# The slots stage of layer 1: batches written out, the next batch's layer norm inside the present one, two of its passes on GpSimd, the x copies on ScalarE

## The chip, the cores and the metric

The kernel runs as one program on one core of a Trainium2 chip. The metric is the device time of one execution in microseconds (us); lower is better. A core has TensorE (PE: matmuls and transposes, which write to PSUM), VectorE (DVE), ScalarE (ACT: function tables and copies), GpSimd (POOL: elementwise, no PSUM) and SyncE (SP, here an issuer of DMAs). The engines run side by side and meet at semaphores only.

## The reference, cut to what matters

Four layers transform `x`, of 4 batches x 1024 tokens x 256 features. Each layer takes the plain layer norm `xn` of `x`, runs an attention on it and, on the same `xn`, a feed-forward part whose output gates the attention's: `x = x + s * silu(f)`. Layer 1's feed-forward is a soft mixture of 16 experts with 16 slots each, 256 slots in all:

```python
x2 = layernorm(xn) * gamma + beta                        # per token, 256 features
logits = l2norm(x2, tokens' features) @ l2norm(mu) * scale   # 1024 x 256 slots
dispatch = softmax(logits, over tokens)
combine = softmax(logits, over slots)
slots = dispatch^T @ x2                                   # 256 x 256
f = combine @ expert(slots)
```

The stage in question computes `x2`, the logits, both softmaxes (as exponentials, with the reciprocals of their sums kept aside) and `slots`. It stores `slots`, the transposed exponentials of `combine` and their reciprocals to HBM. A next stage runs the experts, a third one combines.

## The kernel before

`build_layers` (from L2696) calls one function per stage. Each stage has a block with one program for each engine, and a barrier of all engines behind it. So no work of a stage overlaps that of the next. `soft_slots_stage` (L1946) is the stage of this change. Its sizes are B = 4 batches, S = 1024 tokens as QB = 8 blocks of 128, D = 256 features as KC = 2 chunks of 128, ES = 256 slots as EC = 2 chunks.

The order within an engine is the written order; there is no planner. PSUM tiles are four banks `W`, used in turn: in each batch TensorE fills 22 of them (NB), and one counter `bank_ready` (TensorE) and one `bank_read` (VectorE) pass them on. The work of a batch, which on each engine is a turn of a `Fori` loop (two batches a turn on SP, TensorE and VectorE):

1. VectorE waits for `x`, takes mean and variance of 8 blocks (L2150, L2154), adds epsilon (L2156). ScalarE takes the root (L2109). VectorE takes the reciprocal (L2158), normalises 8 blocks into `x2` (L2160), tells SP that `x` is free, multiplies by gamma (L2163) and adds beta (L2164), each one instruction of 128x2048.
2. ScalarE squares `x2` with a running sum (L2112, eight) and takes the root (L2115). TensorE transposes `x2` into four banks (L2066), VectorE copies them to `x2T` (L2167).
3. TensorE multiplies `x2T` with `mu` (L2076) into four banks; VectorE scales them to the logits `L` (L2176) and takes the row maximum `cmax` (L2179).
4. TensorE transposes `L`, VectorE copies to `LT` (L2182) and takes `dmax` (L2184). ScalarE computes `C = exp(L - cmax)` (L2118, eight), then `exp(LT - dmax)` in place (L2122, two).
5. TensorE transposes `C`, VectorE copies to `CT` (L2188); SP stores it (L2031) with the reciprocals (L2032).
6. TensorE transposes `LT` back (L2090), VectorE copies to `DW` (L2192). TensorE computes the slots from `DW` and `x2` (L2096, 32 matmuls), VectorE scales them (L2196), SP stores them (L2034).

`x` has two buffers: the load of batch b + 2 is issued by SP (L2021) once batch b is normalised. `x2` has one buffer, read until the last slot matmul of its batch. GpSimd has nothing in this stage. In the trace the stage's tiles are called `e_...`, and `x2` appears as `e_x`, like `x`, since numbers are cut from names.

Of the kernel before, what the change touches and what calls it, by code (L numbers as in the profile page):

```python
# [19 lines left out]
ALU = mybir.AluOpType  # L20
# [3 lines left out]
P = 128  # L24
# [1921 lines left out]
def soft_slots_stage(nc, name, consts, xn, gamma, beta, mu, scale, slots, combT, comb_rinv, kept, experts):  # L1946
# [7 lines left out]
    with st.ctx:  # L1954
# [9 lines left out]
        x2 = st.sb("x2", [P, QB, D])  # L1964
# [27 lines left out]
        bank_ready = st.sem("bank_ready")  # L1992
        bank_read = st.sem("bank_read")
        musq_ready = st.sem("musq_ready")
# [15 lines left out]
        NB = 22  # L2010
# [3 lines left out]
        def _(sp):  # L2014
# [4 lines left out]
            def load(i, u):  # L2019
                for h in range(2):  # L2020
                    sp.dma_start(x[:, u, h * TT:(h + 1) * TT, :], one(xn, (i * 2 + u) * 2 + h).rearrange("c p t d -> p (c t) d"))\  # L2021
                      .then_inc(x_in[u], 16)

            def body(i, more):
                for u in range(2):
                    b = i * 2 + u
                    if more:
                        sp.wait_ge(x_used, b + 1)
                        load(i + 1, u)
                    sp.wait_ge(ct_ready, b + 1)  # L2030
                    sp.dma_start(one(combT, b).rearrange("b p e t -> p (b e) t"), CT[:]).then_inc(stored, 16)  # L2031
                    sp.dma_start(one(comb_rinv, b).rearrange("b p t -> (b p) t"), crin[:]).then_inc(stored, 16)  # L2032
                    sp.wait_ge(slot_ready, (b + 1) * EC)
                    sp.dma_start(one(slots, b).rearrange("b (e p) d -> p (b e) d", p=P), slot[:]).then_inc(stored, 16)  # L2034
# [3 lines left out]
            with sp.Fori(0, B // 2 - 1) as i:  # L2038
                body(i, True)
            body(B // 2 - 1, False)  # L2040
# [3 lines left out]
        def _(pe):  # L2044
# [7 lines left out]
            def batch(i, u):  # L2052
                b = i * 2 + u
                k = [0]

                def bank():

                    k[0] += 1
                    pe.wait_ge(bank_read, b * NB + k[0] + 1)
                    return W[(u * NB + k[0]) % 4]  # L2060

# [7 lines left out]
                for c in range(KC):  # L2069
                    transposed(x2, c)  # L2070
                pe.wait_ge(bank_read, b * NB + 1 + 4 + 4)
# [7 lines left out]
                pe.wait_ge(bank_read, b * NB + 1 + 4 + 8)  # L2079
# [12 lines left out]
                pe.wait_ge(bank_read, b * NB + 1 + 4 + 20)  # L2092
                for e in range(EC):
                    w = bank()
                    for t in range(QB):
                        last = pe.matmul(w[:, 0:D], DW[:, t, e * P:(e + 1) * P], x2[:, t, :], start=(t == 0), stop=(t == QB - 1))  # L2096
                    last.then_inc(bank_ready, 1)
                assert k[0] == NB
            with pe.Fori(0, B // 2) as i:
                for u in range(2):  # L2100
                    batch(i, u)

        @block.scalar
        def _(act):
            act.wait_ge(bank_ready, 1)
            act.activation(mun[:, 0], W[0][:, 0:ES], ACT.Sqrt).then_inc(mun_ready, 1)
            with act.Fori(0, B) as b:
                act.wait_ge(var_ready, b + 1)
                act.activation(std[:], vep[:], ACT.Sqrt).then_inc(std_ready, 1)  # L2109
                act.wait_ge(x2_ready, b + 1)  # L2110
                for t in range(QB):
                    last = act.activation(sq[:, t, :], x2[:, t, :], ACT.Square, accum_out=ssq[:, t:t + 1])  # L2112
                last.then_inc(ssq_ready, 1)
                act.wait_ge(ssq_ready, b + 1)
                act.activation(norm[:], ssq[:], ACT.Sqrt).then_inc(norm_ready, 1)  # L2115
                act.wait_ge(logits_ready, b + 1)
# [6 lines left out]
                last.then_inc(disp_ready, 1)  # L2123

        @block.vector
        def _(dve):
# [4 lines left out]

            link(dve.tensor_scalar(mun[:], mun[:], 1e-12, None, ALU.max))
            link(dve.reciprocal(mun[:], mun[:]))
            dve.tensor_tensor(mur[:], mur[:], mun[:].broadcast_to([P, KC, ES]), ALU.mult).then_inc(munit_ready, 1)
            dve.sem_inc(bank_read, 1 + 4)
            LINKS = 9

            def batch(i, u):
                b = i * 2 + u
                link = Chain(dve, dve_self, b * LINKS + 2)  # L2140
                k = [0]

                def bank():

                    k[0] += 1
                    dve.wait_ge(bank_ready, b * NB + 1 + k[0])
                    return W[(u * NB + k[0]) % 4]
                dve.wait_ge(x_in[u], (i + 1) * 32)
                for t in range(QB):
                    last = dve.bn_stats(stats[:, t, :], x[:, u, t, :])  # L2150
# [5 lines left out]
                dve.tensor_scalar(vep[:], mv[:, :, 1], 1e-5, None, ALU.add).then_inc(var_ready, 1)  # L2156
                dve.wait_ge(std_ready, b + 1)
                link(dve.reciprocal(rstd[:], std[:]))  # L2158
                for t in range(QB):
                    last = dve.tensor_scalar(x2[:, t, :], x[:, u, t, :], mv[:, t, 0:1], rstd[:, t:t + 1], ALU.subtract, ALU.mult)  # L2160
                last.then_inc(x_used, 1)
                dve.wait_ge(x_used, b + 1)
# [694 lines left out]
```

## Time and profile before

| | us |
|---|---|
| median of 3 runs | 4099.04 |
| lowest and highest of them | 4095.09, 4099.05 |
| profiled execution, its own time | 4090.73 |
| its span in the trace | 4088.9 |
| slots stage in it, first DMA issue to the next stage's first | 765.59 to 971.41 |

Busy over the whole span: TensorE 81%, VectorE 52%, ScalarE 41%, GpSimd 19%. A span is from the first to the last recorded instruction. The stage in question is some 206 us of it, 5%. Times in rows are counted from the span's start.

### The profile page before, as it was taken

The page shows a single profiled execution, that of the slowest core. Times are in us where ns is not written, and L with a number is a line of the kernel's source. Part 1 is how long each engine was busy: PE and PEld are TensorE (multiplying, and loading weights), DVE is VectorE, ACT ScalarE, POOL GpSimd, SP SyncE. Part 2 cuts the span into 40 slices and gives each one's busy share as a digit, 9 for nine tenths or more (in the row PEclk, how much of TensorE's full clock was granted, in tenths as well). Part 3 has the DMA queues.
Part 4 walks back from the last instruction along what each step waited for, and adds up shares of the span by engine and source line. Part 5 has one row for each costly group of instructions (what it writes and reads, how often), then busy time and mean ns, then how long its engine had stood idle before and what let it go on. Part 6 is the DMA issues. An engine that isn't in the chain of part 4 may idle for free. (4 is left out here: it accounts for less than half of the span.)

```text
span 4088.9 us, 64169 instructions
## 1 busy us (share of the span) xinstructions
PE 3300.9 (81%) x22952; PEld 2442.2 (60%) x22952; DVE 2118.9 (52%) x3327; ACT 1662.9 (41%) x3288; POOL 762.5 (19%) x528
## 2 busy tenths in 40 slices
PE   7897975454688888684888887992987989999999
PEld 6786864453433333473333333662776879898998
DVE  3333227663366676243676760104883237676776
ACT  4233322221156566430565663212112346566665
POOL 0011324101000000011100000004443333434333
PEclk9998987676699999895999998995998989999999
DMA  6211136615435452497354521327763131212120
GB/s 216 105 50 54 41 124 218 192 36 81 128 52 72 68 73 36 156 339 188 71 78 69 75 33 59 128 75 241 212 182 113 41 110 43 74 48 83 50 71 11
DMA packets 357820, 418.73 MB, mean 102 GB/s; under 512 B 95246, under 2 KB 282449, under 8 KB 355041
## 3 DMA queue, kind: packets, MB, share of 16 engines
q1 hardware_dynamic: 348192, 391.94, 35.5%
q10 hardware_dynamic: 6272, 15.21, 2.7%
q0 software_dynamic: 3072, 7.83, 0.7%
q8 instruction: 175, 2.87, 0.3%
q14 instruction: 109, 0.89, 0.1%
HBM read 231.90 MB, written 174.11 MB: 99 GB/s over the span
## 5 line engine op out<-in xcount | busy, mean ns | idle before, releaser
L1677 DVE TENSOR_REDUCE a_pm<-a_SC 128x2 f32<-128x1024 f32 (+3 forms) x640 | 694.4, 1116 | 312.2 <-PE a_SC L1528 200.9
L1641 ACT ACTIVATE a_pT<-a_ST 128x512 f32<-128x512 f32 (+2 forms) x1280 | 642.1, 555 | 422.1 <-PE a_ST L1569 269.5
L1560 PE MATMUL a_ST<-t_qs,t_ks 64*128 64x512 f32 (+3 forms) x1536 | 298.3, 409 | 113.7 <-ACT a_pT L1641 100.5
L1528 PE MATMUL a_SC<-t_ks,t_qs 64*128 64x512 f32 (+3 forms) x1536 | 322.9, 445 | 60.1 <-DVE a_pm L1677 36.0
L1583 PE MATMUL a_OT<-a_pT,a_vp 128*32 128x512 f32 (+3 forms) x3072 | 345.1, 519 | 30.3 <-ACT a_osb L1646 21.7
L1528 PEld LDWEIGHTS a_SC<-t_ks,t_qs 64*128 64x128 f32 x1536 | 146.2, 201 | 319.2 <-DVE a_pm L1677 171.7
L316 PE MATMUL n_R<-n_xs,n_w 128*128 128x512 f32 x1152 | 294.3, 411 | 7.1 <-DVE n_xs L435 7.1
L1151 DVE TENSOR_TENSOR a_pT<-a_T,a_pT 128x512 fp32r<-128x512 f32 (+3 forms) x384 | 202.1, 554 | 180.0 <-ACT a_pT L1101 178.8
L1010 PE MATMUL a_SC<-a_kp,a_qp 128*128 128x512 f32 (+3 forms) x1152 | 276.3, 367 | 18.9 <-DVE a_kp L1179 11.9
L1101 ACT CAST a_pT<-a_T 128x512 fp32r<-128x512 f32 (+3 forms) x384 | 172.2, 484 | 281.9 <-PE a_T L1023 281.9
L1039 PE MATMUL a_O<-a_pT,a_vp 128*128 128x256 f32 (+1 forms) x1920 | 284.1, 289 | 0.3 <-DVE a_oT L1161 0.3
L1560 PEld LDWEIGHTS a_ST<-t_qs,t_ks 64*128 64x128 f32 x1536 | 148.8, 192 | 200.8 <-ACT a_pT L1641 178.4
L316 PEld LDWEIGHTS n_R<-n_xs,n_w 128*128 128x128 f32 x1152 | 223.4, 198 | 54.3 <-DVE n_xs L435 8.4
L1039 PEld LDWEIGHTS a_O<-a_pT,a_vp 128*128 128x128 f32 x1920 | 247.8, 193 | 1.8 <-DVE a_oT L1161 0.5
L1010 PEld LDWEIGHTS a_SC<-a_kp,a_qp 128*128 128x128 f32 x1152 | 191.2, 193 | 39.1 <-DVE a_kp L1179 12.1
L1884 DVE TENSOR_TENSOR f_h<-f_U,f_sg 128x512 f32<-128x512 f32 x96 | 66.3, 691 | 270.0 <-ACT f_sg L1851 270.0
L548 POOL TENSOR_TENSOR n_fin<-n_tc,n_ts 128x1024 f32<-128x1024 f32 x64 | 165.0, 2583 | 202.6 <-DVE n_ts L447 193.3
L1492 POOL COPY a_vp<-a_vin 128x512 f32<-128x512 f32 x32 | 19.6, 614 | 960.0 <-PE a_OT L1583 954.2
L1138 DVE TENSOR_REDUCE a_nmax<-a_SC 128x1 f32<-128x128 f32 (+7 forms) x256 | 192.0, 750 | 7.9 <-PE a_SC L1013 7.3
L1091 ACT ACTIVATE a_prob<-a_SC,a_nmax 128x128 f32<-128x128 f32 (+7 forms) x256 | 193.5, 756 | 0.0
L1918 POOL TENSOR_TENSOR f_h<-f_h 128x512 fp32r<-128x512 f32 x96 | 123.1, 1288 | 374.5 <-ACT f_h L1843 374.5
L1812 PE MATMUL f_G<-f_x,f_wg 128*128 128x512 f32 x576 | 150.2, 397 | 50.7 <-DVEq L1905 47.6
(249 smaller groups left out, 5779.7 us busy)
## 6 DMA issues: line engine op xcount, KB each, us to landing
t_qs<-q_parts SPq DMA_DIRECT2D x144, 128.0 KB, 5.7
t_ks<-k_parts SPq DMA_DIRECT2D x144, 128.0 KB, 6.2
r_w<-in_re_w SPq DMA_DIRECT2D x16, 1024.0 KB, 8.4
q<-n_fin SPq DMA_DIRECT2D x64, 256.0 KB, 3.3
a_raw<-q SPq DMA_DIRECT2D x32, 512.0 KB
xnT<-n_xnT SPq DMA_DIRECT2D x24, 512.0 KB, 4.9
n_g<-g SPq DMA_DIRECT2D x24, 512.0 KB, 6.6
x<-n_xnew SPq DMA_DIRECT2D x24, 512.0 KB, 5.5
```

The source lines that it names most:

```text
L316: last = pe.matmul(R[(n * PJ + j) % len(R)][:, x], wt[a][:, c, at:at + P], xs[b][:, n % 2, c, :], start=term == terms[0], stop=term == ter ...
L1010: last = pe.matmul(SC[k][:, lo:hi], qp[x][:, u % 2, h, qb * P:(qb + 1) * P], kp[y][:, u % 2, lo:hi], start=(x, y) == PAIRS[0], stop=(x, y) ...
L1039: pe.matmul(O[:, 0, a * P:W2], vp[x][:, u % 2, b, :], pT[y][:, p % 2, b, a * P:W2], start=b == 0 and (x, y) == PAIRS[0], stop=b == kbs - 1 ...
L1091: act.activation(prob[:, k, 0:nb[s] * P], SC[k][:, 0:nb[s] * P], ACT.Exp, bias=nmax[:, k:k + 1], accum_out=rsum[:, s % 8:s % 8 + 1]).then_ ...
L1101: act.copy(pT[0][:, p % 2, lo:hi, a * P:(a + 1) * P], T[m % 2][:, 0:(hi - lo) * P].rearrange("p (b q) -> p b q", q=P)).then_inc(pt_hi, 1)
L1138: dve.tensor_reduce(nmax[:, k:k + 1], SC[k][:, 0:nb[s] * P], AX, ALU.max, negate=True).then_inc(m_ready, 1)
L1151: dve.tensor_tensor(pT[1][cols], T[m % 2][:, 0:(hi - lo) * P].rearrange("p (b q) -> p b q", q=P), pT[0][cols], ALU.subtract).then_inc(pt_l ...
L1528: last = pe.matmul(bank_of(q)[:, t, x * w:(x + 1) * w], qs[rows, u, s, qb * P:(qb + 1) * P], ks[rows, u, s, lo:hi], start=x == 0, stop=not ...
L1560: last = pe.matmul(ST[m % len(ST)][:, x * w:(x + 1) * w], ks[rows, u, ss[x], kb * P:(kb + 1) * P], qs[rows, u, ss[x], lo:lo + w], start=x ...
L1583: last = pe.matmul(OT[32 * j:32 * j + 32, lo - h * HALF:HALF], vp[:, u % 2, kb, j, :], pT[:, s % NBUF, j // RT, j % RT, 0:w], start=(kb == ...
L1641: act.activation(dst, src, ACT.Exp).then_inc(e_ready, 1)
L1677: dve.tensor_reduce(dst, src, AX, ALU.max).then_inc(sc_used, 1)
```

## The change

- The four batches are written out on every engine, and semaphore waits are for constants instead of for loop registers.
- `x2` gets a second buffer, by batch parity.
- VectorE's program is cut in `statistics(b)` (step 1 up to epsilon), `normalise(b)` and `batch(b)`. `statistics(b + 1)` stands behind `dmax` of batch b and ahead of its `CT` copies; `normalise(b + 1)` stands behind the `CT` copies and ahead of the `DW` copies.
- The multiply by gamma and the add of beta are GpSimd's, as instructions of the same shape.
- The four copies to `x2T` are ScalarE's. They stand behind the squares and root of the same batch, and have a counter of their own, `x_turned`; `wait_bank` picks the counter by the bank's place in the batch.
- ScalarE's root of the variance, squares and root of the norm of batch b + 1 stand behind the exponentials of batch b.
- TensorE's order is as before. SP's is too, with the batches written out.

```diff
-        x2 = st.sb("x2", [P, QB, D])
+        x2 = st.sb("x2", [P, 2, QB, D])
-        NB = 22
+        NX, NB = 2 * KC, 22
+
+        def wait_bank(eng, g):
+
+            b, k = divmod(g - 4, NB)
+            if g < 4:
+                return
+            if k < NX:
+                eng.wait_ge(x_turned, b * NX + k + 1)
+            else:
+                eng.wait_ge(bank_read, b * (NB - NX) + k - NX + 1)
...
+            def body(b):
+                if b + 2 < B:
+                    sp.wait_ge(x_used, b + 1)
+                    load((b + 2) // 2, b % 2)
+                sp.wait_ge(ct_ready, b + 1)
+                sp.dma_start(combT[b], CT[:]).then_inc(stored, 16)
+                sp.dma_start(comb_rinv[b], crin[:]).then_inc(stored, 16)
+                sp.wait_ge(slot_ready, (b + 1) * EC)
+                sp.dma_start(slots[b].rearrange("(e p) d -> p e d", p=P), slot[:]).then_inc(stored, 16)
...
         @block.scalar
-            with act.Fori(0, B) as b:
+            def spread(b):
                 act.wait_ge(var_ready, b + 1)
                 act.activation(std[:], vep[:], ACT.Sqrt).then_inc(std_ready, 1)
+            def lengths(b):
                 act.wait_ge(x2_ready, b + 1)
                 for t in range(QB):
-                    last = act.activation(sq[:, t, :], x2[:, t, :], ACT.Square, accum_out=ssq[:, t:t + 1])
+                    last = act.activation(sq[:, t, :], x2[:, b % 2, t, :], ACT.Square, accum_out=ssq[:, t:t + 1])
                 last.then_inc(ssq_ready, 1)
                 act.wait_ge(ssq_ready, b + 1)
                 act.activation(norm[:], ssq[:], ACT.Sqrt).then_inc(norm_ready, 1)
+            spread(0)
+            lengths(0)
+            for b in range(B):
+                for c in range(KC):
+                    for h in range(2):
+                        g = b * NB + c * 2 + h
+                        act.wait_ge(bank_ready, g + 1 + 1)
+                        act.copy(x2T[:, c, h * CH:(h + 1) * CH], W[g % 4][:]).then_inc(x_turned, 1)
                 act.wait_ge(logits_ready, b + 1)
...
+                if b + 1 < B:
+                    spread(b + 1)
+                    lengths(b + 1)
         @block.vector
-                link(dve.tensor_tensor(x2[:], x2[:], gm[:].broadcast_to([P, QB, D]), ALU.mult))
-                dve.tensor_tensor(x2[:], x2[:], bt[:].broadcast_to([P, QB, D]), ALU.add).then_inc(x2_ready, 1)
-                for c in range(KC):
-                    for h in range(2):
-                        dve.tensor_copy(x2T[:, c, h * CH:(h + 1) * CH], bank()[:]).then_inc(bank_read, 1)
+                last.then_inc(normal, 1)
+                dve.wait_ge(normal, b + 1)
+                dve.sem_inc(x_used, 1)
...
                 dve.tensor_reduce(dmax[:], LT[:], AX, ALU.max, negate=True).then_inc(lt_ready, 1)
-                dve.wait_ge(stored, b * 48)
+                if b + 1 < B:
+                    statistics(b + 1)
+                if b:
+                    dve.wait_ge(stored, b * 48)
                 for e in range(EC):
                     for h in range(2):
                         dve.tensor_copy(CT[:, e, h * CH:(h + 1) * CH], bank()[:]).then_inc(bank_read, 1)
                 link(dve.reciprocal(crin[:], csum[:]))
+                dve.wait_ge(bank_read, b * (NB - NX) + 12)
                 dve.sem_inc(ct_ready, 1)
+                if b + 1 < B:
+                    normalise(b + 1)
...
+        @block.gpsimd
+        def _(pool):
+            pool.wait_ge(c_in, 96)
+            for b in range(B):
+                pool.wait_ge(normal, b + 1)
+                pool.tensor_tensor(x2[:, b % 2], x2[:, b % 2], gm[:].broadcast_to([P, QB, D]), ALU.mult).then_inc(scaled, 1)
+                pool.wait_ge(scaled, b + 1)
+                pool.tensor_tensor(x2[:, b % 2], x2[:, b % 2], bt[:].broadcast_to([P, QB, D]), ALU.add).then_inc(x2_ready, 1)
```

## Rows read from the trace of the kernel before

**Rows 1.** Page, part 1: busy us (share of the span) and instructions of each engine.

```profile
PE 3300.9 (81%) x22952; PEld 2442.2 (60%) x22952; DVE 2118.9 (52%) x3327; ACT 1662.9 (41%) x3288; POOL 762.5 (19%) x528
```

**Rows 2.** Waits from 764 to 974 us: in total, times, longest.

```profile
PE e_W L2066 <- DVE e_x L2164: 52.8, 4, 14.9
```

**Rows 3.** Timeline, batch 1 to 2: start us, us, engine, line, operation, [idle before].

```profile
872.55 0.48 DVE L2196 TENSOR_SCALAR e_slot<-e_W,e_drin 128x256 f32<-128x256 f32 x1 [2.97 <-PE e_W L2096]
...
874.07 2.71 DVE L2150 BATCH_NORM_STATS2 e_stats<-e_x 128x6 f32<-128x256 f32 x8 [1.03 <-issue]
...
877.60 0.17 DVE L2156 TENSOR_SCALAR e_vep<-e_mv 128x8 f32<-128x8 f32 x1
...
878.29 2.67 DVE L2160 TENSOR_SCALAR e_x<-e_x,e_mv,e_rstd 128x256 f32<-128x256 f32 x8
...
885.64 0.42 ACT L2112 ACTIVATE e_sq<-e_x 128x256 f32<-128x256 f32 x1 [7.63 <-DVE e_x L2164]
...
888.99 0.21 ACT L2115 ACTIVATE e_norm<-e_ssq 128x8 f32<-128x8 f32 x1
...
889.45 0.69 DVE L2167 COPY e_x2T<-e_W 128x512 f32<-128x512 f32 x1 [0.16 <-PE e_W L2066]
...
890.27 7.17 PE L2076 MATMUL e_W<-e_mu,e_x2T 128*128 128x256 f32 x32 [0.86 <-DVE e_x2T L2167]
```

**Rows 4.** Timeline: logits start of batches 0, 1, 3, and the last slot.

```profile
793.14 9.40 PE L2076 MATMUL e_W<-e_mu,e_x2T 128*128 128x256 f32 x32 [0.86 <-DVE e_x2T L2167]
...
841.38 9.18 PE L2076 MATMUL e_W<-e_mu,e_x2T 128*128 128x256 f32 x32 [0.86 <-DVE e_x2T L2167]
...
936.36 9.48 PE L2076 MATMUL e_W<-e_mu,e_x2T 128*128 128x256 f32 x32 [0.86 <-DVE e_x2T L2167]
...
967.83 0.48 DVE L2196 TENSOR_SCALAR e_slot<-e_W,e_drin 128x256 f32<-128x256 f32 x1 [2.97 <-PE e_W L2096]
```

**Rows 5.** Timeline inside batch 0, and one row of batch 2.

```profile
781.15 2.67 DVE L2160 TENSOR_SCALAR e_x<-e_x,e_mv,e_rstd 128x256 f32<-128x256 f32 x8
...
803.49 2.29 DVE L2179 TENSOR_REDUCE e_cmax<-e_L 128x8 f32<-128x2048 f32 x1
...
808.20 2.29 DVE L2184 TENSOR_REDUCE e_dmax<-e_LT 128x2 f32<-128x2048 f32 x1
...
812.92 1.28 ACT L2109 ACT_TABLE_LOAD   x1
...
814.72 2.48 DVE L2192 COPY e_DW<-e_W 128x512 f32<-128x512 f32 x4 [0.22 <-PE e_W L2090]
...
817.34 7.17 PE L2096 MATMUL e_W<-e_x,e_DW 128*128 128x256 f32 x32 [1.33 <-DVE e_DW L2192]
...
898.39 2.29 DVE L2179 TENSOR_REDUCE e_cmax<-e_L 128x8 f32<-128x2048 f32 x1
```

**Rows 6.** Groups of instructions by shape, whole kernel (count | busy us, mean ns).

```profile
L839 POOL TENSOR_TENSOR a_qp<-a_q,a_qp 128x2048 fp32r<-128x2048 f32 x3 | 13.7, 4562 | 228.3 <-ACT a_qp L744 228.3
...
L548 POOL TENSOR_TENSOR n_fin<-n_tc,n_ts 128x1024 f32<-128x1024 f32 x64 | 165.0, 2583 | 202.6 <-DVE n_ts L447 193.3 <-DMA q<-n_fin 8.5 <-DMA k<-n_fin 0.7
...
L1646 ACT COPY a_osb<-a_OT 128x512 f32<-128x512 f32 x64 | 37.9, 593 | 1.1 <-PE a_OT L1583 1.1
```

**Rows 7.** Timeline of ScalarE, an attention stage: where its table load stands.

```profile
112.79 1.90 ACT L744 CAST a_kp<-a_k 128x2048 fp32r<-128x2048 f32 x1
...
114.71 1.28 ACT L750 ACT_TABLE_LOAD   x1
```

**Rows 8.** Timeline, stage before: GpSimd beside a VectorE add.

```profile
701.79 3.25 POOL L548 TENSOR_TENSOR n_fin<-n_tc,n_ts 128x1024 f32<-128x1024 f32 x1 [5.59 <-DVE n_ts L447]
...
702.76 3.36 DVE L471 TENSOR_TENSOR n_xnew<-n_x,n_tmp 128x1024 f32<-128x1024 f32 x1
```

**Rows 9.** Stretches: bounds us, length, TensorE busy, granted clock, DMA share, GB/s.

```profile
828.00:829.00 1.00, 0.00 (x0) 0.71 0.00 0
...
889.00:890.00 1.00, 0.41 (x2) 0.57 0.00 0
...
903.00:904.00 1.00, 0.00 (x0) 0.75 0.00 0
```

More of the change, by code:

```diff
@@ L1992, in soft_slots_stage @@
         bank_ready = st.sem("bank_ready")
+        x_turned = st.sem("x_turned")
         bank_read = st.sem("bank_read")
+        mun_read = st.sem("mun_read")
+        normal = st.sem("normal")
+        scaled = st.sem("scaled")
         musq_ready = st.sem("musq_ready")
@@ L2020, in load @@
                 for h in range(2):
-                    sp.dma_start(x[:, u, h * TT:(h + 1) * TT, :], one(xn, (i * 2 + u) * 2 + h).rearrange("c p t d -> p (c t) d"))\
+                    sp.dma_start(x[:, u, h * TT:(h + 1) * TT, :], xn[(i * 2 + u) * 2 + h])\
                       .then_inc(x_in[u], 16)
[L2024 to L2034, printed above, removed]
+            def body(b):
[7 more added lines that the diff above has]
+                sp.dma_start(slots[b].rearrange("(e p) d -> p e d", p=P), slot[:]).then_inc(stored, 16)
             load(0, 0)
@@ L2050, in _, with batch @@
             pe.wait_ge(munit_ready, 1)
-            def batch(i, u):
-                b = i * 2 + u
-                k = [0]
+            pe.wait_ge(mun_read, 1)
+            def batch(b):
+                k = itertools.count(b * NB)
                 def bank():
-                    k[0] += 1
-                    pe.wait_ge(bank_read, b * NB + k[0] + 1)
-                    return W[(u * NB + k[0]) % 4]
+                    g = next(k)
+                    wait_bank(pe, g)
+                    return W[g % 4]
                 def transposed(src, e):
@@ L2095, in batch @@
                     for t in range(QB):
-                        last = pe.matmul(w[:, 0:D], DW[:, t, e * P:(e + 1) * P], x2[:, t, :], start=(t == 0), stop=(t == QB - 1))
+                        last = pe.matmul(w[:, 0:D], DW[:, t, e * P:(e + 1) * P], x2[:, b % 2, t, :], start=(t == 0), stop=(t == QB - 1))
                     last.then_inc(bank_ready, 1)
[L2098 to L2101, printed above, removed]
+                assert next(k) == (b + 1) * NB
+            for b in range(B):
+                batch(b)
         @block.scalar
@@ L2130, in _ @@
             link = Chain(dve, dve_self)
+            dve.sem_inc(mun_read, 1)
             link(dve.tensor_scalar(mun[:], mun[:], 1e-12, None, ALU.max))
@@ L2134, in _, with statistics @@
             dve.tensor_tensor(mur[:], mur[:], mun[:].broadcast_to([P, KC, ES]), ALU.mult).then_inc(munit_ready, 1)
[L2135 to L2148, printed above, removed]
+            def statistics(b):
+                dve.wait_ge(x_in[b % 2], (b // 2 + 1) * 32)
                 for t in range(QB):
-                    last = dve.bn_stats(stats[:, t, :], x[:, u, t, :])
+                    last = dve.bn_stats(stats[:, t, :], x[:, b % 2, t, :])
                 link(last)
@@ L2159, in batch, with bank @@
                 for t in range(QB):
[L2160 to L2167 removed]
+                    last = dve.tensor_scalar(x2[:, b % 2, t, :], x[:, b % 2, t, :], mv[:, t, 0:1], rstd[:, t:t + 1], ALU.subtract, ALU.mult)
+                last.then_inc(normal, 1)
+                dve.wait_ge(normal, b + 1)
+                dve.sem_inc(x_used, 1)
+            def batch(b):
+                k = itertools.count(b * NB + NX)
+                def bank():
+                    g = next(k)
+                    dve.wait_ge(bank_ready, g + 1 + 1)
+                    return W[g % 4]
                 dve.wait_ge(norm_ready, b + 1)
```

28 lines of the change are left out of this document (15 added, 13 removed).

## The prediction, made before the change was run

> **What bounds the kernel now.** I read the page's busy line first: TensorE is busy 81% of the span and GpSimd 19%, an average over stages that says nothing of this one [rows 1]. The waits of the slots stage do: TensorE stands 52.8 us in four waits for the layer norm's last VectorE add, the longest wait of the stage that recurs once a batch [rows 2]. The reader is to see a chain through all engines in which nobody works ahead. The timeline of one seam shows it: last slot scaled at 873.03 (872.55 + 0.48), 1.03 us of "issue" at the loop's return, statistics from 874.07 to 877.77, normalisation 878.29 to 880.96, the multiply by gamma and the add of beta until 885.64, then ScalarE's squares and TensorE's transposes side by side, the last x2T copy ending at 890.14 and the logits matmuls starting at 890.27 [rows 3].
>
> I measure the stage from logits start to logits start. They are at 793.14, 841.38, 890.27 and 936.36, and the last slot ends at 968.31 [rows 3, 4]. So the periods are 48.24, 48.89 and 46.09 us, and the last batch takes 31.95. The third logits block takes 7.17 us, the others 9.40, 9.18 and 9.48 [rows 3, 4]: the granted clock had risen just before the third (0.57 on average in the slice before it) [rows 9]. What follows this stage waits for all engines at a barrier, so I take each us off the last slot as a us off the kernel.
>
> **The first batch.** Nothing can be done ahead for it. Its normalisation ends at 783.82 (781.15 + 2.67) [rows 5]. Then come GpSimd's multiply and add, each 128x2048. The nearest GpSimd row of that size is 4.56 us [rows 6]; per element the 1024-wide group gives 2 x 2.58 = 5.17 (its mean), and its slow instances 2 x 3.25 = 6.5 [rows 6, 8]. No row has a broadcast second operand on GpSimd. Bounds 4.5 and 6.5, and I take 4.57, since that row has the size. Two of them with three hand-overs of 0.1 give 9.3 us, so x2 is ready at 793.15. Before, VectorE took 4.68 (880.96 to 885.64) [rows 3].
>
> ScalarE then has to finish squares and root (885.64 to 889.20, 3.56 us [rows 3]) before its four copies of x2T, as they stand behind them in its queue; before, VectorE copied beside them. A 128x512 ScalarE copy from PSUM is 0.593 us by its row [rows 6]; four overlap a little at their ends, bounds 1.9 and 2.4, I take 2.2. With 0.15 to TensorE, logits start x2 ready + 5.9, where before it was 4.63 (885.64 to 890.27). First logits: 793.15 + 5.9 = 799.05, a loss of 5.9 us. TensorE's mun_read wait is on a read long done by then: nothing.
>
> **A period after.** From logits start T, cold clock as in batch 0: the second maximum (dmax) ends at T + 17.35 (808.20 + 2.29 - 793.14) [rows 5]. Now VectorE does the next batch's statistics: 3.70 (874.07 to 877.77), to T + 21.1. ScalarE meanwhile ends its last exponential and starts its table load at 812.92, T + 19.8, done at T + 21.1, so the root costs no VectorE wait [rows 5]. Four CT copies at the 2.48 of the four DW copies [rows 5]: T + 23.6; two small reciprocals with their waits, 0.5: T + 24.1; normalisation 2.67 [rows 3]: T + 26.8. From here two paths run:
> GpSimd, 9.3 us: x2 of the next batch ready at T + 36.1, then ScalarE's 5.9: next logits at T + 42.0.
> VectorE's DW copies, 2.48, and slots, 7.17 on TensorE [rows 5]: T + 29.5 to T + 36.7, or T + 38.9 should they begin cold (I add the 2.2 of a cold logits block). The x2 transposes follow at once, and ScalarE only wants the first bank at T + 39.7. This path is hidden, by 0 to 3 us.
> So the slots of the present batch start later than they did (817.34, T + 24.2 [rows 5]), but the whole seam behind them, transposes apart, is gone.
>
> **The clock.** The chain starts at the reduce of cmax, 10.35 after T in batch 0 (803.49) and 8.12 in batch 2 (898.39): 2.23 us for the clock [rows 3 to 5]. Now TensorE waits some 13 us for x2; in the new order it has slots and transposes (9 us of work) directly ahead of the logits, and a gap of 1 to 3 us. After the slots the clock stayed up until about 828.4, 3.9 us after they ended at 824.51; after the short transposes of L it fell 3 us after work (903.5) [rows 5, 9]. I take the logits of batches 1 to 3 at full clock, periods of 42.0, 39.8 and 39.8, and 0.2 us on each for a transpose that ScalarE waits for if slots begin cold.
>
> **The sum.** 799.05 + 42.0 + 2 x 39.8 + 0.6 + a last batch of 29.74 (batch 2's from 890.27 to its slot end; by rows, 31.95 - 2.23 = 29.72, as nothing of a next batch stands in it) = 951.0, against 968.31: 17.3 us less. In the terms of the change: +5.9 first batch, -6.2, -9.1 and -6.3 the three seams, -2.2 the last logits; total -17.9, +0.6. The 1.03 us of loop return is in the second.
> Costed at nothing: the constant waits in place of register ones, the reshaped DMA patterns on SP, same bytes, and the load of batch b+2, which SP issues after x_used as before; it has a whole batch of cover, and without it would show as a wait at the statistics. ScalarE's Exp table load, which stood straight behind the root, now stands behind the copies (as in the attention stage, where two casts came first and the load after [rows 7]), hidden by the 8 to 10 us of logits; uncovered it costs 1.28. SP's queue holds the x load behind the previous slots store; x for batch 3 is asked for only in batch 2. GpSimd is otherwise idle here, its next job is after the barrier.
>
> The page "GPSIMD Engine Reference" of the Trainium skill, section 4.1, advises VectorE for elementwise work and calls GpSimd about twice as slow; the trace agrees (4.56 us a pass against 2.3, half of 4.68). Followed here, with the two passes left on VectorE, it would save 4.6 us in the first batch, but the DW copies of the others would start 4.7 us later, T + 31.4, slots would end at T + 41.3 to 43.5 and the next logits, behind transposes and a last copy (2.7), near T + 45: three times 3 us lost, a sum of 17.3 + 4.6 - 9 = 13 us less. Its section 1 lets the two engines disturb each other where VectorE reads two SBUF inputs: [rows 8] show that, 3.36 us for an add beside 3.25 on GpSimd. By it nothing is lost here, since beside GpSimd VectorE only copies and scales out of PSUM.
>
> **Rivals.**
> A. The clock does not hold: the logits run cold in all batches. Gain 17.9 - 3 x 2.23 = 11.2. For it: the fall 3 us after work in row 903. Against: the longer hold after slots.
> B. The table load comes ahead of the copies: 1.28 in each of 4 batches on the path, gain 12.2. Against: [rows 7].
> C. Slots run cold to their end: 14.3 us (twice 7.17); they end at T + 43.8, next logits need transposes and one more copy: T + 46.7, gain 17.3 - 3 x 4.7 = 3. TensorE idles for some 4 us ahead of them, since its LT transposes end about 1.5 us behind the CT copies (T + 23.6), which speaks for a cold start; against a cold end, every logits block of 9.2 to 9.5 rose on the way.
> D. The other side: GpSimd is slower than its plain rows, through the broadcast operand or VectorE beside it. Both instructions are on the path in all four batches, so each us on one costs 8. At 6.5 us each the gain is 17.3 - 8 x 1.93 = 1.9; it decides the sign from 4.57 + 17.3 / 8 = 6.7 us each, and is slower beyond 0.2% from 7.8. At 8 us: 10 us slower. For it: the missing row and the 3.25 of row 701.79; against: the add on VectorE that explains that row is not there now.
> E. The change does nothing since something else holds the seam (x not loaded, banks not free): within 5 us of before. I see no such wait in the timeline.
>
> **From the cases to numbers.** 0.2% is 8.2 us, about what a measurement tells from no change. Forecast 0.62, A 0.16, B 0.05, C 0.04, D 0.10 (half in the same band, half slower), E 0.03. Faster: 0.62 + 0.16 + 0.05 less some for sizes, 0.80; same 0.13; slower 0.07. The profiled execution took 4090.73 us, 1.8 beyond its span and 8.3 under the median of the runs, 4099.04. The sum is a difference made inside it: 4090.73 - 17.3 = 4073.4 for its like, and 4099.04 - 17.3 = 4081.7 for the median. Range 4077 to 4091: the low end is one more seam's cover and the runs' spread of 4 us, the high end holds A and B with that spread.
>
> **What would show it.** Logits starts 799, 841, 881, 921 and a last slot at 951; GpSimd rows of 4.57 us, eight of them; TensorE's wait for x2 gone in favour of a shorter one for ScalarE's x2T copy; logits blocks of 7.2 us after the first; statistics between dmax and the CT copies; x2T copies back to back straight behind the root. Wrong if the GpSimd rows pass 5.5 us, if a period stays over 45, or if the following stage does not move with the barrier.

## The result and the profile after

| | before | after |
|---|---|---|
| median of 9 runs | 4099.04 | 4074.54 |
| lowest, highest | 4085.90, 4106.81 | 4064.38, 4084.97 |
| profiled execution, its span | 4088.9 | 4083.2 |
| slots stage in it, first DMA issue to the next stage's | 205.8 | 185.1 |
| logits start to logits start, three periods | 48.2, 48.9, 46.1 | 39.6, 39.1, 39.5 |

The ratio of the runs is 0.9945, with a 95% interval of 0.9932 to 0.9958: 22.5 us less, between 17 and 28. The direction was forecast. The median of 4074.54 lies 7.2 us under the predicted 4081.7 and 2.5 us under the range's low end of 4077, so the range missed. Three runs had been known of the kernel before; nine spread over 21 us.

Two words are used below. A *seam* is the stretch from the slots of one batch to the logits of the next. A TensorE block is *cold* where its first part runs at the lower of the two granted clocks that the rows show (0.50, which is 1.2 of 2.4 GHz); the same block of 32 matmuls takes 7.17 us at the full clock and 8.6 to 10.2 us when it is cold.

The timeline of the changed kernel's first batch (start us, us, engine, line, operation, idle time before it and its releaser), which answers to [rows 3, 5]:

```profile
785.84 4.49 POOL L2236 TENSOR_TENSOR e_x<-e_x,e_gamma 128x2048 f32<-128x2048 f32 x1 [31.00 <-DVE e_x L2178]
...
790.41 4.49 POOL L2238 TENSOR_TENSOR e_x<-e_x,e_beta 128x2048 f32<-128x2048 f32 x1
...
794.94 0.42 ACT L2126 ACTIVATE e_sq<-e_x 128x256 f32<-128x256 f32 x1 [12.19 <-POOL e_x L2238]
...
795.05 3.65 PE L2078 MATMUL e_W<-e_ident,e_x 128*128 128x128 f32 x16 [19.53 <-POOL e_x L2238]
...
798.28 0.21 ACT L2129 ACTIVATE e_norm<-e_ssq 128x8 f32<-128x8 f32 x1
...
798.40 2.03 ACT L2138 COPY e_x2T<-e_W 128x512 f32<-128x512 f32 x4
...
800.48 7.17 PE L2088 MATMUL e_W<-e_mu,e_x2T 128*128 128x256 f32 x32 [1.78 <-ACT e_x2T L2138]
```

GpSimd's two passes stand one behind the other and on the path, 4.49 us each. ScalarE's squares start only when they end, its root ends at 798.49 and its four copies at 800.43, and TensorE, which has transposed since 795.05, waits 1.78 us for the copies. From the end of the normalisation (785.69) to the first logits it takes 14.8 us; it was 9.3.

The seam from batch 0 to 1, which was the 17 us from the slots' end to the next logits in [rows 3]:

```profile
822.11 2.67 DVE L2178 TENSOR_SCALAR e_x<-e_x,e_mv,e_rstd 128x256 f32<-128x256 f32 x8
...
824.86 4.51 POOL L2236 TENSOR_TENSOR e_x<-e_x,e_gamma 128x2048 f32<-128x2048 f32 x1 [29.96 <-DVE e_x L2178]
...
824.93 2.48 DVE L2219 COPY e_DW<-e_W 128x512 f32<-128x512 f32 x4
...
827.47 10.01 PE L2108 MATMUL e_W<-e_x,e_DW 128*128 128x256 f32 x32 [4.10 <-DVE e_DW L2219]
...
829.45 4.51 POOL L2238 TENSOR_TENSOR e_x<-e_x,e_beta 128x2048 f32<-128x2048 f32 x1
...
833.99 0.42 ACT L2126 ACTIVATE e_sq<-e_x 128x256 f32<-128x256 f32 x1 [14.47 <-POOL e_x L2238]
...
837.31 1.91 PE L2078 MATMUL e_W<-e_ident,e_x 128*128 128x128 f32 x16
...
837.95 2.05 ACT L2138 COPY e_x2T<-e_W 128x512 f32<-128x512 f32 x4 [0.41 <-PE e_W L2078]
...
840.05 7.17 PE L2088 MATMUL e_W<-e_mu,e_x2T 128*128 128x256 f32 x32 [0.83 <-ACT e_x2T L2138]
```

Two paths start at the normalisation's end, 824.78. GpSimd works beside the DW copies and the slots matmuls. The transposes of the next batch start 0.17 us before the last slot matmuls' recorded end, and the logits 2.1 us after the last slot is scaled, instead of 17.2 (873.03 to 890.27 in [rows 3]). ScalarE's copies start 0.41 us late, "<-PE e_W L2078": the slots, which took 10.0 us here and not 7.17, end just after GpSimd's path does. So neither path has slack to speak of in this seam. In the third it is the same (0.35 us); in the second the slots took 9.0 us, the copies waited for nothing, and GpSimd's path alone set the logits.

The waits of the whole stage in the changed kernel (in total, times, longest), beside TensorE's 52.8 us in [rows 2]:

```profile
ACT e_sq L2126 <- POOL e_x L2238: 55.6, 4, 14.5
...
ACT e_C L2141 <- DVE e_cmax L2200: 36.8, 4, 9.2
```

The wait for x2 is ScalarE's now, 55.6 us, and beside it the other engines work; TensorE waits for x2 only ahead of the first batch, in the row at 795.05.

### The profile page after: what moved, and what is told of

Its sections match the earlier page's. It is cut to its first block and busy times, and to the rows that moved or that the text cites. A ratio compares the mean times of both kernels' runs of the same rounds, so it can differ in the third digit from the quotient of the medians.

```text
span 4083.2 us, 63944 instructions
## 1 busy us (share of the span) xinstructions
PE 3312.5 (81%) x22952; PEld 2448.4 (60%) x22952; DVE 2087.9 (51%) x3303; ACT 1669.6 (41%) x3303; POOL 798.9 (20%) x536
## 5 line engine op out<-in xcount | busy, mean ns | idle before, releaser
L1561 PEld LDWEIGHTS a_ST<-t_qs,t_ks 64*128 64x128 f32 x1536 | 149.6, 193 | 205.8 <-ACT a_pT L1642 181.7
```

What stands on the lines that cost most here:

```text
L1561: last = pe.matmul(ST[m % len(ST)][:, x * w:(x + 1) * w], ks[rows, u, ss[x], kb * P:(kb + 1) * P], qs[rows, u, ss[x], lo:lo + w], start=x ...
```

## Is it the stage alone? The changed kernel and the kernel before, once more

> The changed kernel as it is, once more. In the trace the slots stage (its first DMA issue to the next stage's first) took 185.1 us against 205.8 before, 20.7 less, while the span of the profiled execution was only 5.7 us shorter and the medians lay 24.5 apart. Theory 1: the change acts in its stage alone, always by about 20.7 us, and what is above or below it is the spread of the other stages from run to run. It expects the stage at 185 us within 1, the ratio at 0.995 (20.7/4099), and other stages to differ from the profiled execution by several us either way, both signs. Theory 2: the rest of the 24.5 us is an effect of the change on later stages. It expects later stages shorter in sum by 2 to 5 us in this profile too.

> The kernel before, once more. Both theories of e1_again are told apart by it as well. Theory 1: the slots stage at 205 to 207 us again (the clock may shift it by 2), the span within 15 us of the 4088.9 us of the first, with the difference in the two narrow attention stages and the enter stages. Theory 2 (the change made later stages shorter): the later stages in sum longer than in both profiles of the changed kernel.

Measured: the changed kernel again 0.9944 (0.9923 to 0.9964), median 4069.66; its stage 185.1 us (762.50 to 947.63), the same to a tenth as before. The kernel before again: 1.0000 (0.9983 to 1.0017), its stage 205.4. What comes behind the stage took, in the profiled executions:

| | stage | all that follows it |
|---|---|---|
| before, twice | 205.8, 205.4 | 3117.5, 3124.2 |
| loops written out only | 205.2 | 3123.5 |
| changed, twice | 185.1, 185.1 | 3131.7, 3117.4 |

So the stage repeats within 0.4 us. For the changed kernel a part of that is luck: one profile had the second DMA issue on SP 1.0 us longer and its first logits at the full clock (7.17 us), the other had the short issue and cold first logits (8.64), and the two nearly cancel. A stage time of a single profile is therefore good to some 2 us, not to 0.4. The rest, whose code is the same, moves by 14 us between two executions of one kernel: the last enter stage took 296.8 us and then 287.6 in the changed kernel, 288.8 and 291.0 in the one before; the first narrow attention 591.6, 589.3 against 584.1, 586.8. That is why the span of the first profile is only 5.7 us shorter where its stage is 20.7 us shorter. Theory 2 of e1_again asked for shorter later stages in both; beside the first profile of the kernel before they were 14.2 us longer once and 0.1 shorter once, beside the second 7.5 longer and 6.8 shorter. The profiles of the seven variants e3 to e9 below have 3120.7 to 3131.2 us behind the stage, none less than the 3117.5 of the kernel before. The stage's 20.7 us is 0.9950 of the median, inside both intervals. What moves the other stages from run to run stays open. From here each experiment is read by its stage first and by its ratio second.

## Is it the writing out?

```diff
-                        act.copy(x2T[:, c, h * CH:(h + 1) * CH], W[g % 4][:]).then_inc(x_turned, 1)
+                        dve.tensor_copy(x2T[:, c, h * CH:(h + 1) * CH], W[g % 4][:]).then_inc(x_turned, 1)
...
-        def _(pool):
+                link(dve.tensor_tensor(x2[:, b % 2], x2[:, b % 2], gm[:].broadcast_to([P, QB, D]), ALU.mult))
+                dve.tensor_tensor(x2[:, b % 2], x2[:, b % 2], bt[:].broadcast_to([P, QB, D]), ALU.add).then_inc(x2_ready, 1)
...
                     dve.sem_inc(bank_read, 1)
+                if b + 1 < B:
+                    statistics(b + 1)
+                    normalise(b + 1)
```

> Only the batches written out and the waits on constants: statistics and normalisation back ahead of their batch, gamma and beta back on VectorE, x2T copies back on VectorE. Theory 1 (the chain is the cause): the stage loses no more than the 1.03 us loop return of VectorE, 204 to 205 us against 205.8, ratio 1.000. Rival (loops and register waits cost on every engine, and the gain is theirs): the stage at 190 to 200 us.

Measured: the stage 205.2 us, ratio 1.0013 (0.9996 to 1.0030). In the seam from batch 1 to 2 this kernel has the statistics 0.14 us behind the last slot (871.33 to 871.47), so the 1.03 us loop return of [rows 3] is gone:

```profile
870.85 0.48 DVE L2221 TENSOR_SCALAR e_slot<-e_W,e_drin 128x256 f32<-128x256 f32 x1 [2.90 <-PE e_W L2108]
...
871.47 2.71 DVE L2161 BATCH_NORM_STATS2 e_stats<-e_x 128x6 f32<-128x256 f32 x8
...
883.19 3.67 PE L2078 MATMUL e_W<-e_ident,e_x 128*128 128x128 f32 x16 [12.38 <-DVE e_x L2178]
...
887.64 9.36 PE L2088 MATMUL e_W<-e_mu,e_x2T 128*128 128x256 f32 x32 [0.78 <-DVE e_x2T L2191]
```

TensorE waits 12.38 us for `x2` as before, and the logits block of 9.36 us starts cold. One of the four logits blocks is at the full clock in this profile, as in both of the kernel before. The stage is 0.2 to 0.6 us shorter than theirs, though one DMA issue on SP took 0.8 us longer. The rival falls: loops and register waits are worth at most some 1.4 us here, and the gain is in the order and the placement.

## Is it the overlap, or the engines?

The three parts of the change, each undone alone in the changed kernel. First the overlap:

```diff
                 dve.tensor_reduce(dmax[:], LT[:], AX, ALU.max, negate=True).then_inc(lt_ready, 1)
-                if b + 1 < B:
-                    statistics(b + 1)
...
-                if b + 1 < B:
-                    normalise(b + 1)
...
                     dve.sem_inc(bank_read, 1)
+                if b + 1 < B:
+                    statistics(b + 1)
+                    normalise(b + 1)
```

> The changed kernel with statistics and normalisation of the next batch moved behind the slots of the present one; gamma and beta stay on GpSimd, the x2T copies on ScalarE. Theory 1: the whole gain is in the overlap, and without it GpSimd's 9 us and ScalarE's 5.5 us lie open: logits start to logits start = 29.7 to the slot end + 7.4 statistics, root, normalisation + 9.2 + 5.5 = 52 us, the stage 185 + 3 x 12.4 = 222 us (220 to 226), slower than before by 16. Rival (engine placement is what helps): about 190 to 200 us.

Measured: the stage 218.9 us, ratio 1.0044 (1.0026 to 1.0063), periods of 51.0, 51.2 and 51.4 us. Its timeline:

```profile
826.96 0.48 DVE L2219 TENSOR_SCALAR e_slot<-e_W,e_drin 128x256 f32<-128x256 f32 x1 [2.89 <-PE e_W L2108]
...
827.59 2.71 DVE L2166 BATCH_NORM_STATS2 e_stats<-e_x 128x6 f32<-128x256 f32 x8
...
834.80 4.49 POOL L2235 TENSOR_TENSOR e_x<-e_x,e_gamma 128x2048 f32<-128x2048 f32 x1 [41.90 <-DVE e_x L2178]
...
839.37 4.49 POOL L2237 TENSOR_TENSOR e_x<-e_x,e_beta 128x2048 f32<-128x2048 f32 x1
...
843.90 0.42 ACT L2126 ACTIVATE e_sq<-e_x 128x256 f32<-128x256 f32 x1 [12.12 <-POOL e_x L2237]
...
847.36 2.03 ACT L2138 COPY e_x2T<-e_W 128x512 f32<-128x512 f32 x4
...
849.44 7.17 PE L2088 MATMUL e_W<-e_mu,e_x2T 128*128 128x256 f32 x32 [1.84 <-ACT e_x2T L2138]
```

Here the bill of the new placement lies open: 16.5 us from the last slot's end (827.44) to the squares at 843.90, 5.5 more to the logits. The change without its overlap is 13 us slower than the kernel before. (The 222 us expected were 3 too many; the periods came out 0.8 us shorter each.)

Then GpSimd's passes given back to VectorE:

```diff
                 dve.wait_ge(normal, b + 1)
                 dve.sem_inc(x_used, 1)
+                link(dve.tensor_tensor(x2[:, b % 2], x2[:, b % 2], gm[:].broadcast_to([P, QB, D]), ALU.mult))
+                dve.tensor_tensor(x2[:, b % 2], x2[:, b % 2], bt[:].broadcast_to([P, QB, D]), ALU.add).then_inc(x2_ready, 1)
-        @block.gpsimd ...
```

> The changed kernel with the multiply by gamma and the add of beta back on VectorE, right behind the next batch's normalisation; the rest as changed. Theory 1 (two paths from the normalisation, and TensorE's clock follows the gap ahead of the slots): 4.5 less in the first batch (2 x 2.29 for 2 x 4.5 + 0.1), but the DW copies wait 4.6 longer, the gap ahead of the slots grows from 4 to 8.7 us so that the slots begin at the low clock (10 us), and the logits follow 2.6 behind their end: periods of 44 against 39.4, the stage at 185.1 - 4.5 + 3 x 4.7 = 195 us, ratio 0.997. Rival (GpSimd is the slow one, and VectorE would be the better place): 176 to 182 us.

Measured: the stage 194.2 us, ratio 0.9984 (0.9967 to 1.0000), periods of 44.7, 43.8 and 44.3.

```profile
820.66 2.29 DVE L2182 TENSOR_TENSOR e_x<-e_x,e_gamma 128x2048 f32<-128x2048 f32 x1
...
825.20 2.48 DVE L2221 COPY e_DW<-e_W 128x512 f32<-128x512 f32 x4
...
827.73 9.19 PE L2108 MATMUL e_W<-e_x,e_DW 128*128 128x256 f32 x32 [8.41 <-DVE e_DW L2221]
...
839.50 7.17 PE L2088 MATMUL e_W<-e_mu,e_x2T 128*128 128x256 f32 x32 [0.83 <-ACT e_x2T L2138]
```

The DW copies start behind the passes, TensorE waits 8.41 us for them, and the logits follow the slots. In this order GpSimd, at twice the price a pass, is worth 9 us, where the prediction had worked out 4 (17.3 less 13). The first logits took 8.6 us here as in e1_again, so the clock has no part in these 9. The Trainium skill ("GPSIMD Engine Reference", section 4.1) advises VectorE for elementwise work, with GpSimd about twice as slow for operations with two inputs. On that price the trace agrees (4.5 us a pass against 2.29); followed in this stage, the advice costs the 9 us, though it shortens the first batch by 4.5.

Then ScalarE's copies given back to VectorE:

```diff
-                        act.wait_ge(bank_ready, g + 1 + 1)
-                        act.copy(x2T[:, c, h * CH:(h + 1) * CH], W[g % 4][:]).then_inc(x_turned, 1)
+                        dve.wait_ge(bank_ready, g + 1 + 1)
+                        dve.tensor_copy(x2T[:, c, h * CH:(h + 1) * CH], W[g % 4][:]).then_inc(x_turned, 1)
```

> The changed kernel with the four x2T copies back on VectorE, ahead of its norm arithmetic; the rest as changed. Theory 1: the copies run beside ScalarE's squares in the first batch (1.1 us less: 4.47 for 5.54), but in the three seams they wait for the slots' end and its scaling anyway and cost 0.62 each for 0.49 (0.5 more each): 185.1 - 1.1 + 1.5 = 185.5 us, no change. Rival (standing behind the squares costs 1.1 in every batch): 180.7 us.

Measured: the stage 185.6 us, ratio 0.9953 (0.9934 to 0.9972), as theory 1 had it. Its first logits were cold (9.00 us), so the first batch hides up to 2 us of this comparison. Within that, this part of the change neither gains nor costs.

## Which path sets the period, and what the clock does

```diff
                 pool.wait_ge(normal, b + 1)
+                pool.tensor_tensor(spare[:], x2[:, b % 2], gm[:].broadcast_to([P, QB, D]), ALU.mult).then_inc(scaled, 1)
+                pool.wait_ge(scaled, 2 * b + 1)
                 pool.tensor_tensor(x2[:, b % 2], x2[:, b % 2], gm[:].broadcast_to([P, QB, D]), ALU.mult).then_inc(scaled, 1)
```

> The changed kernel with a third GpSimd pass of 4.5 us ahead of the two in each batch, whose result (a spare tile) nobody reads. Theory 1 (GpSimd's passes, then ScalarE's squares and copies, set each period): + 4.6 in the first batch and + 4.2 in each of three periods (there was 0.4 us of slack behind the squares), the stage at 185.1 + 17 = 202 us. Rival (the present batch's slots on TensorE set the period, GpSimd is hidden): + 4.6 in the first batch and at most 1 to 2 in each period, 190 to 195 us.

Measured: the stage 208.8 us, 23.7 more than the changed kernel and not 17; ratio 1.0025 (1.0004 to 1.0046). The rival is out. But neither theory had the size: 4.5 us came in the first batch, and the periods were 45.6, 46.7 and 45.3, up by 6.1, 7.7 and 5.8. Of that the logits blocks of batches 0, 1 and 2 make 2.0, 3.1 and 1.7 (9.17, 10.23 and 8.86 us for 7.17), which leaves 4.1, 4.6 and 4.1: the 4.2 of theory 1. So GpSimd's path does set the period, and the rest is the clock. The first seam's timeline, and TensorE in stretches (bounds, length, busy, granted clock, DMA share, GB/s):

```profile
837.94 4.51 POOL L2241 TENSOR_TENSOR e_x<-e_x,e_beta 128x2048 f32<-128x2048 f32 x1
...
842.51 1.97 PE L2079 MATMUL e_W<-e_ident,e_x 128*128 128x128 f32 x16 [1.11 <-POOL e_x L2241]
...
848.02 9.83 PEld L2089 LDWEIGHTS e_W<-e_mu,e_x2T 128*128 128x128 f32 x32 [3.78 <-ACT e_x2T L2139]
```

```profile
844.00:845.00 1.00, 0.47 (x5) 1.00 0.86 286
...
847.00:848.00 1.00, 0.00 (x0) 0.71 0.11 38
...
848.00:849.00 1.00, 0.98 (x2) 0.50 0.00 0
...
851.00:852.00 1.00, 1.00 (x3) 0.50 0.00 0
```

The pass makes a gap of 3.55 us between the transposes and the logits where it had been 0.83. The granted clock falls at the end of the gap (0.71 on average in the slice to 848, then 0.50), and the logits block takes 10.23 us where it took 7.17. The same happened in the other two seams, at gaps of 3.54 us (8.86 and 8.60). The 2.0 us of the first period are another matter: they are the first batch's logits, which have no seam ahead of them. What the three seams show is the prediction's rival A at work, at a gap that the changed kernel does not reach. Its own gaps ahead of the logits are 0.83, 1.31 and 0.83 us, and all three blocks took 7.17.

Its slow slots have a part in that, as an estimate from the rows shows. Stretches of TensorE in the changed kernel, after [rows 9]:

```profile
799.00:800.00 1.00, 0.00 (x0) 0.95 0.00 0
...
824.00:826.00 2.00, 0.00 (x0) 1.00 0.59 223
...
826.00:828.00 2.00, 0.54 (x1) 0.60 0.00 0
...
834.00:836.00 2.00, 2.00 (x11) 1.00 0.00 0
...
838.00:840.00 2.00, 1.22 (x12) 1.00 0.51 143
```

After the LT transposes TensorE stands idle for 4.10 us, the clock falls at 826 to 828, the slots start at half of it and take 10.0, 9.0 and 9.9 us; by the transposes it is up again. Had they taken 7.17, they would have ended 2.8 us earlier, and GpSimd's path would have made a gap of about 3 us ahead of the logits (an estimate: x2 ready at 833.96, the transposes done at some 836.6, the logits at some 839.6). What the clock does at that length in this place isn't shown.

In the first batch the clock is no matter of the kernel: the same 1.78 us gap gave a logits block of 7.17 us in one profile of the changed kernel (clock up at 799, 0.95 in that slice) and of 8.64 in the other, whose clock was still at 0.50 when the block started:

```profile
795.56 8.64 PE L2088 MATMUL e_W<-e_mu,e_x2T 128*128 128x256 f32 x32 [1.78 <-ACT e_x2T L2138]
```

Over all profiles these first logits took 7.17 us in five (the changed kernel, e2, e3, e7, e9) and 8.6 to 9.2 in the other five of kernels after (e1, e4, e5, e6, e8). Each stage time here has that much chance in it.

## A version that beats both

The prediction's sum says what to do: both paths start at the next batch's normalisation, so do it earlier. VectorE waits at the head of each batch for the first logits; the statistics fit there. ScalarE's root moves ahead of its exponentials, and the normalisation ahead of the CT copies. The second edit gives the first batch's passes to VectorE, where nothing hides GpSimd.

```diff
                         act.copy(x2T[:, c, h * CH:(h + 1) * CH], W[g % 4][:]).then_inc(x_turned, 1)
+                if b + 1 < B:
+                    spread(b + 1)
...
                 link(dve.tensor_scalar(rnorm[:], rnorm[:], sc[:], None, ALU.mult))
+                if b + 1 < B:
+                    statistics(b + 1)
...
                 dve.tensor_reduce(dmax[:], LT[:], AX, ALU.max, negate=True).then_inc(lt_ready, 1)
-                    statistics(b + 1)
+                    normalise(b + 1)
...
+                if b == 0:                 # e8 only
+                    link(dve.tensor_tensor(x2[:, 0], x2[:, 0], gm[:].broadcast_to([P, QB, D]), ALU.mult))
+                    dve.tensor_tensor(x2[:, 0], x2[:, 0], bt[:].broadcast_to([P, QB, D]), ALU.add).then_inc(x2_ready, 1)
```

> The changed kernel with statistics of the next batch moved up to the head of VectorE's batch (it waits there for the first logits), its root ahead of ScalarE's exponentials, and its normalisation ahead of the CT copies. Theory 1 (the path normalisation, GpSimd, squares, copies and the path of the slots both start where the normalisation ends): normalisation ends at T + 18.1 instead of T + 24.3, the slots at T + 30.5 instead of T + 37, next logits at T + 33 instead of T + 39.4. The stage at 185.1 - 3 x 6.3 = 166 us, up to 173 if the clock falls in the seams; ratio about 0.990. Rival (x of the next batch or the banks bind once the order is earlier, or VectorE is full): no less than 180 us.

> As e7_early, and gamma and beta of the first batch alone on VectorE, where nothing can hide GpSimd. Theory 1: 4.5 us less than e7_early, the stage at 161.5 us if that one is at 166, ratio about 0.989. Rival (the clock, at its low level after the shorter wait, takes it back): within 1 us of e7_early.

Measured: e7 0.9932 (0.9909 to 0.9956), the stage 168.6 us, periods of 34.0, 34.0 and 34.0, all slots and logits blocks at 7.17. (Its stage is 37.2 us under the first profile of the kernel before, 0.9909 of the median, at the very end of the interval.) e8 0.9912 (0.9888 to 0.9936), the stage 166.2. The timeline of e7's second seam shows what was left over from the T + 33 worked out:

```profile
851.23 4.52 POOL L2237 TENSOR_TENSOR e_x<-e_x,e_gamma 128x2048 f32<-128x2048 f32 x1 [24.86 <-DVE e_x L2179]
...
856.68 7.17 PE L2108 MATMUL e_W<-e_x,e_DW 128*128 128x256 f32 x32 [0.89 <-DVE e_DW L2220]
...
863.69 1.28 ACT L2129 ACT_TABLE_LOAD   x1
...
864.98 0.21 ACT L2129 ACTIVATE e_norm<-e_ssq 128x8 f32<-128x8 f32 x1
...
865.10 2.03 ACT L2138 COPY e_x2T<-e_W 128x512 f32<-128x512 f32 x4
...
867.18 7.17 PE L2088 MATMUL e_W<-e_mu,e_x2T 128*128 128x256 f32 x32 [1.58 <-ACT e_x2T L2138]
```

With the variance's root gone from ScalarE's place behind the exponentials, its table load (1.28 us) stands open between squares and root; 5.54 us of squares, root and copies become 6.8, and the period 34.0.

e8's first batch came 4.4 us sooner to its logits, as theory 1 had it, and gave 2.6 us back in the first period (36.5): its first logits took 8.86 and its slots 8.88 us. So its stage gained 2.3, half of what theory 1 said; half a microsecond of even that is DMA issue ahead of the work, which was longer in e7's profile. The rival had the clock as the cause, and the clock it was. Its reason, the shorter wait ahead, isn't shown: in four profiles TensorE waits the same 15.09 us for `x2` of the first batch, and the first logits took 8.62 us (e5) and 8.86 (e8), but 7.17 in e2 and e9:

```profile
794.38 8.86 PE L2088 MATMUL e_W<-e_mu,e_x2T 128*128 128x256 f32 x32 [1.89 <-ACT e_x2T L2138]
...
793.07 7.17 PE L2088 MATMUL e_W<-e_mu,e_x2T 128*128 128x256 f32 x32 [1.54 <-ACT e_x2T L2140]
```

The first line is e8's, the second that of e9 below. In e8 the clock had come up before the block (1.00 from 793 to 795) and fell again inside it (0.82 on average from 795 to 796, then 0.50 until 799).

The last step moves that root behind the copies:

```diff
                 last.then_inc(ssq_ready, 1)
+
+            def root(b):
                 act.wait_ge(ssq_ready, b + 1)
                 act.activation(norm[:], ssq[:], ACT.Sqrt).then_inc(norm_ready, 1)
...
                         act.copy(x2T[:, c, h * CH:(h + 1) * CH], W[g % 4][:]).then_inc(x_turned, 1)
+                root(b)
```

> As e8_early_first, with ScalarE's root of the squared lengths moved behind the four x2T copies. In e7_early the table load for that root (1.28 us) stands open between the squares and the root, 863.69 to 864.97, and the copies behind it. Theory 1 (ScalarE's queue sets the next logits, with the load in it): copies start as soon as the first transposes are in PSUM (0.7 us behind the squares), the root needs to be there only for the first scaling of logits, 2 us later; 0.7 less in each of three periods and 0.2 in the first batch, 2.3 us less than e8's stage (which was 36 us under the stage before). Rival (the scaling of logits then waits for the root and gives it back): no change, within 0.3 us.

Measured: 0.9889 (0.9865 to 0.9912), median 4052.05, the stage 162.8 us, 3.5 less than e8. It is the fastest kernel here, but for the most part not by its mechanism. Its periods are 33.2, 34.2 and 34.5 against e8's 36.5, 34.0 and 34.0. The first period gives 3.4, since logits and slots took 7.17 us this time; beside e7, where they did too, it is 0.8 shorter, which is what theory 1 asked for. The first batch gives another 0.8, the other two periods take 0.7 back. In these two the rival held:

```profile
860.40 7.17 PE L2088 MATMUL e_W<-e_mu,e_x2T 128*128 128x256 f32 x32 [0.83 <-ACT e_x2T L2140]
...
861.66 0.21 ACT L2131 ACTIVATE e_norm<-e_ssq 128x8 f32<-128x8 f32 x1
...
862.61 2.71 DVE L2170 BATCH_NORM_STATS2 e_stats<-e_x 128x6 f32<-128x256 f32 x8
...
866.23 3.22 DVE L2206 TENSOR_SCALAR e_L<-e_W,e_rnorm 128x256 f32<-128x256 f32 x8
```

The copies are sooner, but the statistics stand in VectorE's queue behind the arithmetic that waits for the root, and the first scaling of logits starts 5.8 us after the logits matmuls, not 2.4 as in e8. In the first batch no table load is due for that root, and the transposes of the logits start 8.15 us after the logits, against 9.10 in these two periods. The statistics ahead of that arithmetic should give both; no run shows it. The interval of the ratio overlaps e8's.

## Why the forecast was right in its course and missed its range

Point by point, by its own terms:

| term | forecast | measured |
|---|---|---|
| GpSimd's pass | 4.57 | 4.49 to 4.51, eight times |
| normalisation's end to first logits | 15.2 | 14.8 |
| period 1 | 42.0 + 0.2 | 39.6 |
| periods 2, 3 | 39.8 + 0.2 | 39.1, 39.5 |
| last batch | 29.74 | 29.73 |
| sum, from the normalisation's end | -17.3 | -21.8 |

**First batch.** It held: the loss of 5.9 us came as 5.5 (14.8 for 9.3). The broadcast operand, for which there was no row, costs nothing on GpSimd; the bound of 6.5 and rival D are out.

**The period.** The order of the steps, and the two paths from the normalisation, stand as described. The path over the slots was said to be hidden by 0 to 3 us, with 2.2 us for a cold start; cold slots cost 1.8 to 2.8 us, and in two seams this path came out 0.35 and 0.41 us behind the other. GpSimd's first pass starts 24.4 us after the logits in place of the 24.6 worked out (26.8 less the 2.23 for the clock).

**The clock.** This is the step of the sum that failed: its first period, put at 42.0 + 0.2 us, measured 39.6. It is the largest part, 2.6 us, of the 4.5 by which the sum fell short. The first batch's logits were put at the low clock, 2.2 us dearer, as they are in [rows 4]. In the first profile after they took 7.17; in the second 8.64, and that period was 40.8. So 42.0 was 1.2 to 2.4 too long, and how much of it is chance of the execution: the same kernel shows both. That the slots would begin cold was held open for 0.2 us a seam; they did begin cold in all three, and cost 0 to 0.4 us a seam.

**The seams' remainder.** Two further periods came 0.9 and 0.5 us short of the forecast, and the first batch 0.4, from hand-overs and ScalarE's copies, which take 2.03 for four (2.2 had been taken). With the 2.6 of the first period that makes 4.5 us too little gain. One microsecond was lost ahead of the stage's work: the second DMA issue on SP took 1.39 us for 0.43. It took 0.42 in the second profile, so it is no part of the change.

**The barrier.** What follows does start 3.1 us after the last slot as before (947.88 + 0.48 to 951.50; 968.31 to 971.41), so the stage's gain moves on whole.

**The range.** The width failed with it: "the low end is one more seam's cover and the runs' spread of 4 us". The stage's gain was 20.7 us and not 17.3, so the sum was 3.4 us short; 4099.04 - 20.7 is 4078.3, still inside the range. The other 3.8 us down to the measured median lie inside the interval of the ratio, and no run ties them to the change. A spread taken from three runs was put at 4 us; the nine runs of this result spread over 21, and runs of the kernel before lay between 4077.9 and 4111.5 in one later series. The base was uncertain by as much: the median of the kernel before was 4099.04 here and 4093.28, 4094.33 and 4091.29 in three later series of 33, 23 and 17 runs.

**The rivals.** A's mechanism exists and e4_third_pass shows it, at gaps of 3.54 and 3.55 us; the changed kernel's were 0.83 to 1.31, and its logits behind a seam all took 7.17. B: the load stood behind the copies (800.44 in the first batch, 1.28 us, hidden), as [rows 7] had it. C: slots began cold but ended at the full clock after 9.0 to 10.0 us. E: no wait for x; for a bank ScalarE's copies waited 0.41 and 0.35 us, and TensorE's LT transposes 1.3 us for the CT copies, which is on neither path.

## What to carry to other kernels

When a stage is a chain over engines, measure it from a fixed point of one batch to the same point of the next and write the two longest paths from where they part; the edit that counts moves that point forward, and an engine at twice the price a pass is the right place if the other engine's queue leads to the other path (9 us here). Measure the last queue position too: a table load or a wait for a root, harmless in one order, lies open in the next. And take the width of a range from the spread of runs of the whole kernel, not from the working of its stage.

## What the runs showed of the hardware

The stages behind the change, with unchanged code, differed by 14.3 us in sum between two profiled executions of one kernel, while the stage in question repeated within 0.4 us, or some 2 where its chances don't cancel: 5 us in 4100 are better seen in the stage than in the total. TensorE's clock made a chain more than additive: 4.5 us more on GpSimd cost up to 7.7 us a period, since a gap of 3.55 us ahead of a matmul block put its first part to 1.2 GHz, while a clock that was up behind slots stayed up over the gaps of 0.83 to 1.59 us in every seam of the changed kernel and of e5 to e9. That is no rule for any short gap: in the first batch of e8 the clock had come up during the transposes and fell inside the logits block that followed 1.89 us later. And in the changed kernel a cold slots block cost next to nothing (0 to 0.4 us a seam), since GpSimd's path was as long. GpSimd's passes over 128x2048 did not change beside VectorE's copies out of PSUM: 4.49 us alone, 4.50 to 4.51 beside them.
